# Wider logits and index products, a memset behind each indirect DMA, and a shorter one-hot ring, in a recurrent layer between two routed feed-forward layers

**Profiler page.** One profiled execution on the slowest core, in us unless ns is written; L12 is line 12 of the kernel. 1 busy time (PEld: TensorE's weight loads), 2 busy tenths in 40 slices (PEclk: granted clock), 3 DMA queues, 4 the chain that ended last, 5 costly groups with the idle time before them and its releaser, 6 DMA issues.

```text
span 836.3 us, 14602 instructions
## 1 busy us (share of the span) xinstructions
PE 686.1 (82%) x4493; PEld 639.1 (76%) x4493; DVE 334.9 (40%) x1168; ACT 232.9 (28%) x948; POOL 317.5 (38%) x359
## 2 busy tenths in 40 slices
PE   7968888778879788696888984599999677988994
PEld 6868877678769678696877773488899566977994
DVE  3327893414223424251524540014344443445552
ACT  1112211323332323132332211121444222423341
POOL 1540592543144312525151347204422443234452
PEclk9759997859885957588786756566999777979898
DMA  8846501423231312223231011301443222323660
GB/s 309 296 128 213 179 23 14 132 82 96 87 109 58 103 58 66 70 73 98 60 95 23 26 36 55 101 1 39 127 129 120 79 92 71 109 86 121 196 201 10
DMA packets 58474, 83.05 MB, mean 99 GB/s; under 512 B 10031, under 2 KB 30386, under 8 KB 57888
## 3 DMA queue, kind: packets, MB, share of 16 engines
q1 hardware_dynamic: 49392, 64.20, 23.8%
q0 software_dynamic: 8864, 17.78, 7.5%
q10 hardware_dynamic: 144, 0.14, 0.1%
HBM read 65.81 MB, written 16.72 MB: 99 GB/s over the span
## 4 chain that ended last, share of the span: by engine, by line
PE 68%; another core or an unknown queue 14%; issue 8%; DVE 5%; ACT 3%; DMA 1%; POOLq 0%; ACTq 0%; SPq 0%; DVEq 0%
PE yp L1619 17%; PE hp L1606 16%; PE z L1629 15%; PE hp L1634 8%; PE mT L1506 3%; PE xTp L1597 2%; PE z L1588 2%; PE lg L1544 2%; PE z L1577 1%; ACT s_sb L1447 1%; ACT hsT L1439 1%; PE z L1544 1%; DVE hot L1273 1%; DVE r_sb L1333 1%
## 5 line engine op out<-in xcount | busy, mean ns | idle before, releaser
L1629 PEld LDWEIGHTS z<-hsT,w_all 128*128 128x128 f32 x1024 | 200.3, 235 | 144.5 <-issue 65.0
L1629 PE MATMUL z<-hsT,w_all 128*128 128x16 f32 x1024 | 192.0, 265 | 110.7 <-issue 55.9
L1619 PE MATMUL yp<-projT,s_sb 128*128 x1192 | 216.7, 319 | 18.2 <-ACT s_sb L1447 11.1
L1439 ACT ACTIVATE hsT<-z 128x16 f32<-128x16 f32 x512 | 94.3, 184 | 454.2 <-PE z L1629 305.3
L1606 PE MATMUL hp<-xT_sb,w_sb 128*128 128x128 f32 x1192 | 209.1, 312 | 0.0
L1333 DVE TENSOR_SCALAR r_sb<-hp 128x512 f32<-128x512 f32 x149 | 102.7, 689 | 249.4 <-PE hp L1606 136.5
L1619 PEld LDWEIGHTS yp<-projT,s_sb 128*128 128x128 f32 x1192 | 176.5, 217 | 21.0 <-issue 20.8
L1606 PEld LDWEIGHTS hp<-xT_sb,w_sb 128*128 128x128 f32 x1192 | 181.5, 222 | 0.3
L1447 ACT ACTIVATE s_sb<-r_sb 128x256 f32<-128x256 f32 (+1 forms) x245 | 111.7, 456 | 82.6 <-issue 52.4
L1115 POOL DMA_INDIRECT out_dram<-y_sb,xs_sb x71 | 70.1, 988 | 107.6 <-DVE y_sb L1340 81.2
L1109 POOL DMA_INDIRECT back<-ys_dram,pos x64 | 60.9, 951 | 123.2 <-DMA ys_dram<-y_sb 63.9
(11 more groups left out here) (151 smaller groups left out, 529.4 us busy)
## 6 DMA issues: line engine op xcount, KB each, us to landing
w_sb<-fc_dram SPq DMA_DIRECT2D x149, 256.0 KB
ys_dram<-y_sb SPq DMA_DIRECT2D x78, 64.0 KB, 1.5
xs_sb<-xs_dram SPq DMA_DIRECT2D x71, 65.0 KB
hsT<-in_x_rows_dram SPq DMA_DIRECT2D x16, 256.0 KB, 3.8
hsT<-in_x_cols_dram SPq DMA_DIRECT2D x3, 1024.0 KB, 14.6
fc_sb<-in_fc_in_dram SPq DMA_DIRECT2D x4, 512.0 KB, 5.3
projT<-in_proj_in_dram SPq DMA_DIRECT2D x1, 2048.0 KB, 11.1
fc_dram<-fc_sb SPq DMA_DIRECT2D x8, 256.0 KB
```

Source lines behind the costliest of these rows:

```text
L1439: act.activation(state(t), z_step(t), ACT.Tanh).then_inc(s_h, 1)
L1619: mm = pe.matmul(yp[:, 0:D], s_sb[:, g % 2, h, :], projT[:, bass.ds(offsets[g] + h * D, D)], start=(h == 0), stop=(h == HC - 1))
L1629: pe.matmul(z_step(t), WhT, state(t - 1) if t else hsT[:, 0:B], start=False, stop=True, skip_group_check=True).then_inc(s_mm, 1)
```

**Starting point.**

| what | value |
|---|---|
| median of three executions (lowest to highest) | 849.96 us (840.65 to 853.93) |
| the profiled execution's own time; its span | 838.02 us; 836.3 us |
| TensorE busy, instructions | 686.1 us (82%), 4493 |
| VectorE, ScalarE, GpSimd busy | 334.9, 232.9, 317.5 us |
| mean granted clock of TensorE | 0.794 |
| mean DMA traffic | 99 GB/s |
| chain that ended last: PE; another core or an unknown queue; issue | 68%; 14%; 8% |

**Task.**

```python
def _L0_attn_ref(x, Wi, bi, Wh, bh):          # a recurrence over T = 512
    xi = jnp.einsum('btd,hd->bth', x, Wi) + bi
    def step(h, xt):
        h_new = jnp.tanh(xt + h @ Wh.T + bh)
        return (h_new, h_new)
    _, hs = jax.lax.scan(step, h0, jnp.swapaxes(xi, 0, 1))
    return jnp.swapaxes(hs, 0, 1)

def _L0_ffn_ref(x, router_w, expert_fc, expert_proj):   # E = 8 experts, one per token
    logits = jnp.einsum('btd,ed->bte', x, router_w)
    expert_ids = jnp.argmax(softmax(logits), axis=-1)
    mask = one_hot(expert_ids, E)
    h = jnp.square(relu(jnp.einsum('btd,edh->ebth', x, expert_fc)))
    return jnp.einsum('ebtd,bte->btd', jnp.einsum('ebth,edh->ebtd', h, expert_proj), mask)

# x is 16 x 512 x 128 in f32, hidden size of an expert 512
x = x + 0.5 * _L0_ffn_ref(_layernorm(x), ...)
x = x + _L0_attn_ref(_layernorm(x), ...)
x = x + 0.5 * _L0_ffn_ref(_layernorm(x), ...)
```

**Patch.** Both kinds of small product get operands padded with zeros to 128 columns (`rwc`, `eqt`), GpSimd runs a memset of 400 columns of a scratch tile behind each indirect DMA, one of which waits for the memset before, the ring of one-hot pieces is five deep, the second pass's groups are 7, 3, 3, 1, 1 and 1 units, and the planner's constants differ, so that the order of the work does too.

```diff
--- before.py
+++ after.py
@@ -24,7 +24,7 @@
 FIRST = [4, 12]
 GRAIN = [1, 2]
 MIDDLE = [1] * 16
-SECOND = [8, 2, 3, 1, 1, 1]
+SECOND = [7, 3, 3, 1, 1, 1]
 PAD = 8
 
 W = D + 2
@@ -40,9 +40,9 @@
 NORMED = 2
 FILL = 256
 DEPTH = 4
-HOTS = 6
+HOTS = 5
 IDLE = 2
-REST = 0
+REST = 400
 JMAX = UR * max(FIRST + SECOND)
 VMAX = max(n // g for n, g in zip(FIRST, GRAIN))
 SMAX = JMAX + E - 1
@@ -52,7 +52,7 @@
 FIRST_IN = [("cols", i) for i in range(FIRST[0])] + [("landed",)] + [("fc", i) for i in range(FCS)] + [("proj",)] + [("cols", i) for i in LATER]
 ARRIVE = {"cols": [3.4 + 0.8 * i for i in range(FIRST[0])] + [23.0 + 3.2 * i for i in range(len(LATER))],
           "fc": [10.0, 11.5, 13.0, 14.0], "proj": 20.0, "rows": [34.0 + 1.2 * u for u in range(FIRST[0])] + [45.0 + 2.0 * u for u in range(NU - FIRST[0])]}
-PR = {"lat1": 44.958, "lat2": 142.438, "lat3": 24.549, "last": -412.325, "hor": -3.061, "beat": 7.809, "put": 26.057, "dve": 3.044, "act": -0.322, "pe": -1.0, "early": 1.947, "load": 0.092, "hold": -403.157, "late": 26.816, "gather": -41.232, "scatter2": 291.803, "fetch": -167.81, "slack": -155.593}
+PR = {"lat1": 317.13, "lat2": 230.174, "lat3": -30.24, "last": -472.607, "hor": 65.326, "beat": 1.723, "put": -120.179, "dve": 2.508, "act": 0.415, "pe": -0.984, "early": 2.791, "load": 0.767, "hold": -207.944, "late": -122.862, "gather": -278.073, "scatter2": 505.514, "fetch": -278.424, "slack": -26.428}
 TURNS = ("turn", "turn2", "hadd", "centre")
 
 
@@ -223,7 +223,7 @@
     line = []
     lg_owner, lg_last, lg_after, given = None, None, {}, set()
     turns_of, logits_of, est, held = [], [], {}, []
-    clock, begun, busy, moved = 1.0, 3.1, 1.1, 8.0
+    clock, begun, busy, moved = 1.0, 3.1, 1.1, 40.0
 
     def ahead_of(r):
         if not r.second:
@@ -390,7 +390,7 @@
         at = max(pe, need)
         for _ in range(n):
             while at >= begun + WINDOW:
-                clock = 0.5 if moved < 12 and clock == 1.0 else 1.0 if busy > 0.95 * WINDOW else clock
+                clock = 0.5 if moved < 12.4 else 1.0
                 begun, busy, moved = begun + WINDOW, 0.0, 0.0
             d = max(SUB, columns * 2 / 2400) * (1 if clock == 1.0 else SLOW)
             busy, moved = busy + d, moved + columns / 128
@@ -421,7 +421,7 @@
             def split(p, half):
                 if p[0] == "logits":
                     yield ("turn", p[1], p[2]) if p[1].second else ("cols", piece_of(p[1].u0 + p[2])), lg_after.get(p[1].index)
-                    at = matmuls(4, 8, need[0])
+                    at = matmuls(4, 128, need[0])
                 else:
                     yield ("turn2", p[1]), ("h", UNIT * (p[1] - 1) - 1) if p[1] >= 2 else None
                     at = matmuls(2, 256, need[0])
@@ -477,7 +477,7 @@
                     ev[p] = matmuls(max(1, round(rank_time(p[1]) / SUB)), 64, need[0])
                 elif p[0] == "index":
                     yield ("hot",) + p[1:], ("eq",) + p[1:]
-                    ev[p] = matmuls(8, 55, need[0])
+                    ev[p] = matmuls(8, 128, need[0])
 
         def on_act():
             def do(d, key, two=None):
@@ -758,7 +758,7 @@
         w_all = sb("w_all", [P, 2 * P + E + 2])
         WiT, WhT, rwT = w_all[:, 0:P], w_all[:, P:2 * P], w_all[:, 2 * P:2 * P + E]
         bi, bh = w_all[:, 2 * P + E:2 * P + E + 1], w_all[:, 2 * P + E + 1:2 * P + E + 2]
-        rwc = sb("rwc", [P, E])
+        rwc = sb("rwc", [P, P])
         bias = sb("bias", [P, 1])
 
         ident = sb("ident", [P, P])
@@ -820,7 +820,7 @@
         past_i = sb("past_i", [P, 1], I32)
         eoff = sb("eoff", [P, len(first)], I32)
         hot = sb("hot", [P, HOTS, UR, P])
-        eqt = sb("eqt", [P, HOTS, UR, SMAX])
+        eqt = sb("eqt", [P, HOTS, UR, P])
         index = sb("index", [P, len(first), SMAX], I32)
 
         NS = len(second) + len(POOLS) - 1
@@ -1040,6 +1040,7 @@
             pool.memset(open1[:, 0, :], 0.0).then_inc(s_const, 1)
             pool.memset(count[:, :, 0:PAD, :], 0.0).then_inc(s_const, 1)
             pool.memset(list_f[:, :], float(DUMMY)).then_inc(s_const, 1)
+            pool.memset(eqt[:, :, :, :].rearrange("p h q s -> p (h q s)"), 0.0).then_inc(s_const, 1)
             for r in second:
                 if r.opens:
                     pool.memset(listed[:, second.index(r) + r.pool:second.index(r) + r.pool + 1], float(r.lo)).then_inc(s_const, 1)
@@ -1364,9 +1365,10 @@
 
             dve.wait_ge(s_const, 1)
             dve.tensor_scalar(level[:, :], ident[:, :], -1.0 / D, None, ALU.add).then_inc(s_level, 1)
+            dve.memset(rwc[:, E:P], 0.0).then_inc(s_rw, 1)
             dve.wait_ge(s_rwp, 1)
-            dve.tensor_copy(rwc[:, :], yp[:, 0:E]).then_inc(s_rw, 1)
-            dve.wait_ge(s_const, 12 + len(POOLS))
+            dve.tensor_copy(rwc[:, 0:E], yp[:, 0:E]).then_inc(s_rw, 1)
+            dve.wait_ge(s_const, 13 + len(POOLS))
             link(dve.tensor_copy(kio[:, :], kio_i[:, :]))
             dve.tensor_scalar(pref[:, :], kio[:, 0:E], -1.0, float(E), ALU.mult, ALU.add).then_inc(s_kc, 1)
             dve.tensor_tensor(lower[:, :, :], kio[:, 0:E].unsqueeze(1).to_broadcast([P, E, E]),
@@ -1541,7 +1543,8 @@
                     j = 4 * i + q
                     src = xrt[:, m % 2, :] if r.second else xnT[:, i, :] if r.index == 0 else raw(r.u0 + i)
                     cols = src[:, q * P:(q + 1) * P]
-                    mm = pe.matmul(bank(r)[:, j * E:(j + 1) * E], cols, rwc[:, :], start=True, stop=True)
+
+                    mm = pe.matmul(bank(r)[:, j * E:j * E + P], cols, rwc[:, :], start=True, stop=True)
                 if half:
                     mm.then_inc(s_logits, 1)
 
@@ -1574,7 +1577,7 @@
                     pe.wait_ge(s_hot, 4 * hot_pool_no[r.index, i])
                 pe.wait_ge(s_eq, eq_no[r.index, i])
                 for q in range(UR):
-                    mm = pe.matmul(bank(r)[:, 0:S], hot[:, u % HOTS, q, :], eqt[:, u % HOTS, q, 0:S], start=(i == 0 and q == 0),
+                    mm = pe.matmul(bank(r)[:, 0:P], hot[:, u % HOTS, q, :], eqt[:, u % HOTS, q, :], start=(i == 0 and q == 0),
                                    stop=(i == r.nu - 1 and q == UR - 1), skip_group_check=True)
                 mm.then_inc(s_index, 1)
 
@@ -1645,8 +1648,8 @@
             pe.matmul(yp[:, 0:E], level[:, :], rwT, start=True, stop=True).then_inc(s_rwp, 1)
             for _ in range(IDLE):
                 keep_warm(True)
-            pe.wait_ge(s_const, 12 + len(POOLS))
-            pe.wait_ge(s_rw, 1)
+            pe.wait_ge(s_const, 13 + len(POOLS))
+            pe.wait_ge(s_rw, 2)
 
             for b in beats:
                 now, after, last = b.tile, tile_at(b.at + 1), tile_at(b.at - 1)
```

**Estimate beforehand.** The prediction took the recurrence to set the end: 512 steps, each a matmul of 16 columns, then a tanh. Its terms, 850 - 60 - 10 + 8 + 8 + 10, gave about 806 us; it forecast 803 us, range 750 to 855.

**Effect.** New time over old: 0.734, so faster.

The kernel after takes 614.16 us (median of four executions, 610.88 to 615.59), against 845.31 us for the kernel before (831.05 to 853.93): a ratio of 0.734, 95% interval 0.725 to 0.743. I had forecast 803 us and a range of 750 to 855.

What follows compares the result with a forecast made beforehand.

Steps and rivals of the forecast that it cites:

- ScalarE's 118.7 us of waits for no known work: In the recurrence: ScalarE has its step's matmul done and still waits, 118.7 us in 34 waits, where GpSimd issues back to back.
- Its backlog: On GpSimd: a long run of indirect DMA issues every 1.26 us builds a backlog that delays signals between the engines.
- half of the 118.7 us: On the recurrence's path: the longer pace dissolves half of ScalarE's unexplained waits, some 60 us off.
- the clock: On TensorE: idling less, it should be granted its clock more often, perhaps 10 us off.
- The cost of the padding: Logits' matmuls and index products: 128 columns cost 5 to 10 us together, entered as 8 us in the sum.
- The cost of the slower GpSimd: On GpSimd: 119 us more work over 277 issues, on an engine busy 38%, mostly while it would wait.
- the later tiles of the second pass's first group: First second-pass group: 28 tiles scattered at 1.7 us, 48 us, instead of 32 at 1.26 us, 40 us; 8 us added.
- other delays: Elsewhere in the kernel: other delays like the first group's later tiles add 10 us.
- The pace: GpSimd's time between indirect DMA issues: an estimated 0.43 us of memset stretches it from 1.26 to 1.7 us.
- The rival: Gaps come from something the pace doesn't touch, only the slower GpSimd stays: about 880 us; chance of slower 0.14.

**Why the prediction had the sign right and the size wrong.**

**The cause of the outcome.** The memset behind each indirect DMA brought most of it. Put alone into the kernel before, with the order of all other work untouched, it took the time from 827 to 649 us, a ratio of 0.786, where the whole change has 0.734; taken alone out of the kernel after, it gave everything back (825 and 841 us in two executions). What it does is hold the indirect DMAs 1.57 us apart instead of 1.26 us. At 1.26 us, runs of them go with late releases from TensorE to ScalarE and VectorE, by 2 to 8 us each in the stretches read, and the 512-step recurrence stands still meanwhile. At 1.57 us there is no such wait. That it is the time between them is shown by memsets of one column, which left the pace at 1.25 us and the time at 853 us, and by the same memsets given four at a time after every fourth DMA, which left four issues 1.27 us apart, 94.6 us of such waits, and the time at 718 us. The prediction had this: it read ScalarE's 118.7 us of waits for no known work as late signals, since they lay where GpSimd issued back to back. Its backlog, as a word for what happens inside, is not shown (see what stays open).

**The first step that failed: how many gaps the pause would close.** The prediction let it dissolve half of the 118.7 us, 60 us off the path. It dissolved all of them. The half was a hedge with no row behind it. With the memset alone, TensorE's idle time fell from 150.2 to 57.6 us, by 92.6 us. VectorE's waits of the same kind, which the prediction did not look at (98.1 us behind one line alone), went too.

**The larger miss: the clock.** The prediction put 10 us for it, with no row behind that either (its terms add up to 806 us, 3 more than it forecast). With the memset alone the mean granted clock rose from 0.794 to 0.923 and TensorE's busy time, for the same 4493 matmuls, fell from 686.1 to 585.6 us: 100.5 us, as much as the gaps themselves. This could have been bounded from the page before: its clock row read 5 to 7 in half of the 40 slices. A stall in a chain like this costs itself and then the slow matmuls behind it. The Trainium skill, page "TensorE: Matmul & The Clock Gate", section "HAM oscillation — how this bites in real kernels", tells of a kernel whose waits for DMAs sent the clock back to half again and again. The traces here agree as far as the gaps go, 0.794 to 0.923 by closing them; but with the narrow products put back into the kernel after, the clock also stayed at half in 50 us of which TensorE was busy 48.8.

**The cost of the padding had the wrong sign.** The prediction charged 8 us for moving 128 columns instead of 8, 23 or 55. At a clock of 0.99 each logits' matmul of the second pass did grow, from 240 to 279 ns, 3 us of busy time for 128 of them. But the clock stood higher with the wide ones: the padding alone took the kernel before from 827 to 801 us, and taking it out of the kernel after cost 18 us (632.6 against 614.2 us, measured at two times, between which the kernel before itself differed by 2%; as ratios to it, 0.766 against 0.734) and brought the clock from 0.989 to 0.924.

**The cost of the slower GpSimd was not measured by itself.** The prediction charged 8 us for the later tiles of the second pass's first group and 10 us for other delays. GpSimd did 126 us more work, 452 ns per memset where 430 were estimated. With the memset alone GpSimd came to 20% of the chain of waits, in a kernel 178 us shorter; in the kernel after it is 5%. The pace, too, grew by 0.31 us and not by 0.43, since a memset partly fills the 0.30 us that lay between issues before.

**The order of the work.** The new order, the ring of five and the groups of 7, 3 and 3 units were not told apart from one another. Together they are worth about 17 us with the memset in (649.4 us with the old order against 632.6 with the new one, both with narrow columns, measured together). Without it, the new order is no gain: 825 and 841 us against 796 and 807 with the old one, both padded. So the order pays only beside the pause.

**The rival** of the prediction, gaps that the pace doesn't touch and 880 us, fell with the result: the pace alone took all of them away.

What stays open is what in the chip holds the releases back, and where between 1.26 and 1.57 us the harm begins: no pace between was tried. The Trainium skill, page "DMA: Bandwidth & Descriptors", section "SWDGE vs HWDGE vs iDMA", says that GpSimd computes the descriptors of its DMAs in software and appends them to rings in SBUF, which the DMA engines drain. A ring that fills faster than it drains would fit waits that grow over a run, as the tanh's do in the run of the kernel before that ends at 528.4 us (3.3, 3.6, 3.3, 6.1 and 8.9 us). No run here shows the ring itself, but the trace speaks against such a queue in the packets: for the 19 indirect DMAs issued from 505.6 to 528.4 us, the last of the 32 packets of each ended 1.9 us (15 scatters) or 2.1 to 2.2 us (the 4 gathers behind them) after its own issue, and the longest wait went on until 533.2 us, when all packets were done. Over the whole kernel before, the median is 2.11 us for the fourth to sixth issue of a run and 2.14 us from the eleventh on. Nor does any run show the waits in an execution without the profiler: every execution here was a profiled one.

**What to carry to other kernels.**

When a chain of waits shows an unknown releaser and the gaps fall into runs of indirect DMAs from GpSimd, spread them evenly before looking elsewhere: here 0.45 us of scratch writes after each, on an engine with slack, was worth 21%. In the kernel after, the same rest given after every fourth brought about half as much as after each (from 825 us or more without it to 718, against 614). Count a gap on TensorE twice where the clock row shows it falling: once for the idle time, once for the matmuls that then run at half clock. And where small matmuls run beside a clock that falls, try them padded to 128 columns: here that cost 39 ns for each of the second pass's logits and gave 18 to 26 us back in the whole.

**What the runs showed of the hardware.**

- At 1.26 us from one indirect DMA of 128 rows to the next, ScalarE's tanh waited 1.7 to 8.9 us for TensorE, 34 times in the kernel before; each of these waits began at the second issue of a run or later and lasted to the fourth or beyond. At 1.57 us there was none in 277 issues, in any of three kernels. DMA traffic in one such stretch was low (53 GB/s, a DMA share of 0.17, from 510 to 530 us of the kernel before).
- The delay is one-sided in the stretches read: TensorE to ScalarE and VectorE 2 to 8 us late, ScalarE to TensorE within 0.3 us.
- The packets of the indirect DMAs did not fall behind along a run: from issue to the last packet's end, a median of 2.11 us at the fourth to sixth issue and 2.14 us from the eleventh on.
- A memset of 400 columns on GpSimd took 452 ns, of one column 123 ns behind a DMA.
- TensorE's clock stayed at 1.2 GHz over 50 us with TensorE busy 48.8 of them, in steps of 16 columns, 256-column fillers and 55-column products; the same work with products of 128 columns, from 100 to 150 us of the kernel after, ran at 2.4 GHz throughout.
